# Two units of maxima, one key projection and one load are moved within the strip of a windowed-attention kernel

## The chip, the cores and the metric

The kernel runs on one core of a Trainium2 chip. The time is the device time of one execution in microseconds, and the kernels are compared by the median of their runs; lower is better.

## The reference, cut to what matters

Each pixel block of 8 x 8 queries attends to a 14 x 14 window of keys around it (HALO-style attention), 8 heads of 32 channels, on a normalised input, and the input is added to the result:

```python
xh = group_norm(x)                                  # x: (8, 256, 96, 96), 32 groups
q  = einsum('bchw,oc->bohw', xh, q_weight)          # split in 12 x 12 blocks of 8 x 8 pixels
kv = einsum('bchw,oc->bohw', xh, kv_weight)         # padded by 3, windows of 14 x 14
attn = einsum('bnqd,bnkd->bnqk', q, k) * 32**-0.5
attn = softmax(attn + rel_h(q) + rel_w(q), axis=-1) # relative logits from q
out  = x + einsum('bnqk,bnkd->bnqd', attn, v)       # back to (8, 256, 96, 96)
```

## The kernel before, in words

An image is worked off in 12 strips (`t`), each one row of 12 blocks. A strip has 13 steps (`s`), and a `Fori` loop runs the 12 strips, written out, once for each of the 8 images: 96 strips in all. In each step TensorE (PE) forms the scores of one pair of tiles (`scores`, lines 694 and 701), does what the tables put in that step, and multiplies the exponentials that ScalarE made of the scores with the values (`weigh`, line 719).

Two tables put further work into the steps, and all engines walk through them in the same order:

- `PLANS` (from `plan(t)`) holds projection tasks. They are named by kind and indices: ("Q", 2, g, part) queries of strip t+2, ("K", 2, g, half) keys of strip t+2, ("V", ...) and ("W", ...) values, ("B", 1, g, odd) the relative logits of strip t+1, ("N", ahead, half) the transposition of a half of the maxima. "K 11" below is the last half of group 1's keys, ("K", 2, 1, 1). A task goes through one of two PSUM banks `proj`; ScalarE copies the high part (`proj_hi`), VectorE subtracts and writes the low part (`proj_lo`).
- `MAXIMA` maps a step to (ahead, first, last): in that step the units first to last-1 of strip t+ahead. A strip has 24 units (`UNITS`). A unit is 4 matmuls of 256 columns on PE (line 680) into bank `mxb[unit % 2]` and one reduction on VectorE (line 1013). The PE half of unit n waits until the reduction of unit n-2 has left its bank. The first two units of a step stand ahead of the step's tasks, a third one behind them (`units(s, late)`). `AHEAD` is the number of units of the first strip that are done ahead of the loop.

Besides, VectorE ends each pair of blocks with `window(w)`: after steps 3, 5, 7, 9 and 11 windows 0 to 4, and after step 12 window 5. It waits for the last `weigh` of its blocks, takes a reciprocal from PSUM (line 1021) and scales the result (line 1025). `weigh` at an even step may only start on a `pvb` bank when the window that used it before is done. VectorE runs its queue in order, so whatever stands behind a window waits for it.

SyncE writes projected queries, keys (`knat`) and logits to DRAM and loads them back, spread over the heads, in an order that is written out by hand, and it too waits in order. `load_q` fetches the queries of the next strip (three transfers a group); the logits B of step 2 read them (`moved_q`). `load_b` fetches logits into `qs` and `bl`, `load_shift` the maxima into `bl`; both must be there at step 6 of the strip (`moved_b`, `moved_s`). `load_k` fetches keys that are read only from step 6 of the strip after. ScalarE may overwrite `knat` when `store_k` has landed.

Of the kernel before, what the change touches and what calls it, by code (L numbers as in the profile page):

```python
# [17 lines left out]
NB = SIDE // BLOCK  # L18
# [22 lines left out]
def kslot(u):  # L41
    return 4 if u == EDGE else (0, 2, 1, 3)[u % 4]
# [19 lines left out]
def plan(t):  # L62
    steps = [[] for _ in range(TILES)]
    top, edge = t == 0, t == NB - 2
    low = t == NB - 1
    group = t == STATS
    steps[0] = [("V", 0, 3)] + ([("W", 0, 3)] if top else [])
    steps[2] = [("K", 2, 0, 0), ("B", 1, 0, 0)]
    steps[3] = [("N", 0, 1), ("K", 2, 0, 1), ("B", 1, 0, 1)] + ([("G", 0)] if group else [])
    steps[4] = [("V", 1, 0)] + ([("W", 1, 0)] if low else []) + [("B", 1, 1, 0)]  # L70
    steps[5] = ([("Z", 0)] if edge else []) + [("K", 2, 1, 0), ("B", 1, 1, 1)]
    steps[6] = [("Q", 2, 0, 0)] + ([("G", 1)] if group else [])
    steps[7] = [("Q", 2, 0, 1)] + ([("Z", 1)] if edge else [])
    steps[8] = [("V", 1, 1)] + ([("W", 1, 1)] if low else []) + [("Q", 2, 1, 0)]
    steps[9] = [("Q", 2, 1, 1)]
    steps[10] = [("N", 1, 0)]
    steps[11] = [("K", 2, 1, 1)]
    steps[12] = [("V", 1, 2)] + ([("W", 1, 2)] if low else [])
    return steps

# [7 lines left out]
NPRO = len(PRO)  # L88
PLANS = [plan(t) for t in range(NB)]
AT = {}  # L90
_n = 0
# [10 lines left out]
def at(t, task):  # L102

    return NPRO + (AT[t, task] if t >= 0 else AT[NB - 1, task] - TASKS)
# [6 lines left out]
def tiles_of(m):  # L111
# [4 lines left out]


UNITS = [(m, g) for g in range(2) for m in range(6)] + [(m, g) for m in range(6, NB) for g in range(2)]
MAXIMA = {0: (0, 18, 20), 1: (0, 20, 22), 2: (0, 22, 24), 6: (1, 0, 3), 7: (1, 3, 6), 8: (1, 6, 9), 9: (1, 9, 12),
          10: (1, 12, 14), 11: (1, 14, 16), 12: (1, 16, 18)}  # L120
AHEAD = 18


def units(s, late):

    ahead, a, b = MAXIMA.get(s, (0, 0, 0))
    return [(ahead, k) for k in (range(a + 2, b) if late else range(a, min(a + 2, b)))]


def build(nc, x, wq, wk, wv, relr, masks_c, keyhot_c, bhot_c, ident_c, mean8_c, out):  # L130
    ctx = ExitStack()
    with ctx:
# [126 lines left out]
        def _(sp):  # L259
# [17 lines left out]
            def head_rows(mem, k):  # L277
                return mem[:, k, :].rearrange("(h d) c -> d h c", h=GH)

            def store_q(g, number):  # L280
                sp.wait_ge(proj_lo, number + 1)
                sp.sem_inc(passed_sp, 1)
                sp.dma_start(q_mem[g], qnat[:, g]).then_inc(stored_q[g], 16)

            def load_q(par, g, n):
                sp.wait_ge(stored_q[g], n)
                sp.sem_inc(passed_sp, 1)
                for copy, k in enumerate((0, 0, 1)):
                    sp.dma_start(qs[DH * copy:DH * copy + DH, par, GH * g:GH * g + GH, :], head_rows(q_mem[g], k))\
                        .then_inc(moved_q[g], 16)  # L290

            def store_b(g, number):
                sp.wait_ge(proj_lo, number + 1)
                sp.sem_inc(passed_sp, 1)
                sp.dma_start(b_mem[g], qnat[:, g]).then_inc(stored_b, 16)

            def load_b(par, g, n):
                sp.wait_ge(stored_b, n)
                sp.sem_inc(passed_sp, 1)
                sp.dma_start(qs[96:P, par, GH * g:GH * g + GH, :], head_rows(b_mem[g], 0)).then_inc(moved_b[g], 16)  # L300
                sp.dma_start(bl[64 * g:64 * g + DH, par], head_rows(b_mem[g], 1)).then_inc(moved_b[g], 16)

            def store_k(g, number, before):
                if before is not None:
                    sp.wait_ge(moved_k[g], before)
                    sp.sem_inc(passed_sp, 1)
                sp.wait_ge(proj_lo, number + 1)
                sp.sem_inc(passed_sp, 1)
                sp.dma_start(k_mem[g], knat[:]).then_inc(stored_k, 16)

            def load_k(u, g, n):
                sp.wait_ge(stored_k, n)
                sp.sem_inc(passed_sp, 1)
                for copy, k in enumerate((0, 1, 0)):
                    sp.dma_start(ks[DH * copy:DH * copy + DH, GH * g:GH * g + GH, kslot(u), :],  # L315
                                 head_rows(k_mem[g], k)).then_inc(moved_k[g], 16)

            def store_z(g, number):
                sp.wait_ge(proj_lo, number + 1)
                sp.sem_inc(passed_sp, 1)  # L320
                sp.dma_start(z_mem[g], knatz[:]).then_inc(stored_z, 16)

            def load_z(g, n):
                sp.wait_ge(stored_z, n)
                sp.sem_inc(passed_sp, 1)
                for copy, k in enumerate((0, 1, 0)):
                    sp.dma_start(ks[DH * copy:DH * copy + DH, GH * g:GH * g + GH, kslot(EDGE), :],
                                 head_rows(z_mem[g], k)).then_inc(moved_z, 16)

            def store_shift(half, number):  # L330
                sp.wait_ge(proj_hi, number + 1)
                sp.sem_inc(passed_sp, 1)
                for h in range(2):
                    sp.dma_start(s_mem[half].rearrange("g (p h) (m q) -> h (g p) m q", h=2, q=NQ)[h],
                                 nmt[:, half, NQ * h:NQ * h + NQ]).then_inc(stored_s, 16)

            def load_shift(par, half, n):
                sp.wait_ge(stored_s, n)
                sp.sem_inc(passed_sp, 1)
                sp.dma_start(bl[DH:DH + 65:64, par, :, 6 * NQ * half:6 * NQ * half + 6 * NQ], s_mem[half])\  # L340
                    .then_inc(moved_s, 16)
# [26 lines left out]
            with sp.Fori(0, IMGS) as b:  # L368
                p0 = sp.snap(b * TASKS)
                s0 = sp.snap(b * (NB * STEPS))  # L370
                q0 = sp.snap(b * (16 * NB))
                n0 = sp.snap(b * (32 * NB))
                h0 = sp.snap(b * (64 * NB))
                z0 = sp.snap(b * 32)
                k0 = sp.snap(b * (NB * MK))
                for t in range(NB):
                    now, nxt = t % 2, (t + 1) % 2
                    sp.wait_ge(st_done, s0 + (t * STEPS + 1))
                    sp.sem_inc(passed_sp, 1)
                    for g in range(GROUPS):  # L380
                        load_q(nxt, g, q0 + 16 * (t + 2))
                    store_shift(1, p0 + at(t, ("N", 0, 1)))
                    store_k(0, p0 + at(t, ("K", 2, 0, 1)), k0 + (t + 2) * MK)
                    store_b(0, p0 + at(t, ("B", 1, 0, 1)))
                    load_k((t + 2) % NB, 0, n0 + 16 * (2 * t + 5))
                    load_shift(now, 1, h0 + 64 * t + 64)
                    load_b(nxt, 0, n0 + 16 * (2 * t + 3))
                    if t == NB - 2:
                        store_z(0, p0 + at(t, ("Z", 0)))
                    store_b(1, p0 + at(t, ("B", 1, 1, 1)))  # L390
                    if t == NB - 2:
                        load_z(0, z0 + 48)
                    load_b(nxt, 1, n0 + 16 * (2 * t + 4))
                    store_q(0, p0 + at(t, ("Q", 2, 0, 1)))
                    if t == NB - 2:
                        store_z(1, p0 + at(t, ("Z", 1)))
                    store_q(1, p0 + at(t, ("Q", 2, 1, 1)))
                    if t == NB - 2:
                        load_z(1, z0 + 64)
                    store_shift(0, p0 + at(t, ("N", 1, 0)))  # L400
                    load_shift(nxt, 0, h0 + 64 * t + 96)
                    store_k(1, p0 + at(t, ("K", 2, 1, 1)), k0 + (t + 2) * MK)
                    load_k((t + 2) % NB, 1, n0 + 16 * (2 * t + 6))
# [151 lines left out]
        def _(pe):  # L555
# [170 lines left out]
            for k, item in enumerate(PRO):  # L726
                if item[0] == "N":
# [3 lines left out]
                    pe.wait_ge(moved_z, 2 * MZ)  # L731
                    for unit in range(AHEAD):
                        maxima(0, unit, unit)
# [155 lines left out]
        def _(dve):  # L889
# [141 lines left out]
            for k, item in enumerate(PRO):  # L1031
                if item[0] == "N":
                    for unit in range(AHEAD):
                        maxima(0, unit, unit)
# [117 lines left out]
```

## Time and profile before

| | |
|---|---|
| median of 3 runs | 5765.98 us (5764.17 to 5775.97) |
| profiled execution: time, span | 5772.44 us, 5770.8 us |
| busy share: PE, VectorE, ScalarE, GpSimd | 86%, 61%, 42%, 41% |
| granted clock of PE, mean share of full speed | 0.972 |
| DMA | 159 GB/s |

The span runs from the first to the last instruction. PE is the busiest engine; its idle time, and who ends it, is what a change of order can move. Everything else is only as long as it is because it waits for PE, or PE for it. The loop of 96 strips starts at 147.78 us and ends at 5750.4 us of the span, so a strip takes 58.4 us.

### The profile page before, as it was taken

To read this page: it belongs to the slowest core of one execution; us is meant where nothing else is said; L and a number is where in the kernel's file an instruction comes from. 1 tells how busy PE (TensorE), PEld (TensorE's weight loads), DVE (VectorE), ACT (ScalarE), POOL (GpSimd) and SP (SyncE) were. 2 spreads that over 40 slices of the span, in tenths; PEclk is the share of its full clock that TensorE was granted. 3 is DMA by queue.
4 is the path that set the end of the run, shared out by engine and by line. 5 is a ranking of instruction groups with operands and counts; after the bars stand their busy time and mean duration, and the time that the engine had idled before them with its cause. 6 is when DMAs were issued, how large, how long until landed. Compare 5 with 4: busy or idle time off the path is not lost.

```text
span 5770.8 us, 299176 instructions
## 1 busy us (share of the span) xinstructions
PE 4944.2 (86%) x125621; PEld 3465.7 (60%) x125621; DVE 3494.2 (61%) x6212; ACT 2449.4 (42%) x5048; POOL 2344.2 (41%) x2822
## 2 busy tenths in 40 slices
PE   3888888888888888888888888888888888889887
PEld 1666666666566666666566666566666665666665
DVE  3566656666565655666556666566655666556665
ACT  1444444444444444444444444444444444444443
POOL 4334334343334343444334343434343444334443
PEclk8999999999999999999999999999999999999999
DMA  6555455555555554555455555455454555555545
GB/s 208 151 157 169 139 160 166 161 158 148 160 155 173 150 160 140 170 157 168 144 149 169 158 161 154 148 158 169 147 168 143 171 158 161 150 161 167 165 145 148
DMA packets 438447, 915.17 MB, mean 159 GB/s; under 512 B 72538, under 2 KB 282402, under 8 KB 436802
## 3 DMA queue, kind: packets, MB, share of 16 engines
q1 hardware_dynamic: 336610, 587.43, 35.2%
q0 software_dynamic: 100448, 307.89, 17.4%
q8 instruction: 1034, 16.94, 1.3%
q14 instruction: 355, 2.91, 0.2%
HBM read 573.87 MB, written 321.20 MB: 155 GB/s over the span
## 4 chain that ended last, share of the span: by engine, by line
PE 61%; DVE 12%; issue 11%; DMA 9%; SPq 3%; ACT 3%; DVEq 1%; POOL 0%; ACTq 0%; POOLq 0%
PE pvb L719 15%; PE stb L701 8%; PE mxb L680 7%; PE proj L581 7%; PE proj L611 7%; PE proj L599 7%; DVE rr L1021 6%; PE proj L629 6%; PE stb L694 5%; DMA k_mem<-knat 4%; DMA bl<-b_mem 3%; DVE nm L1013 2%; SPq L315 1%; DVE osc L1025 1%; ACT qnat L812 1%
## 5 line engine op out<-in xcount | busy, mean ns | idle before, releaser
L861 ACT ACTIVATE prob<-stb 128x512 f32<-128x512 f32 (+1 forms) x2496 | 1276.8, 562 | 1941.7 <-PE stb L701 1939.4
L1013 DVE TENSOR_REDUCE nm<-mxb 128x2 f32<-128x448 f32 x2322 | 1346.1, 615 | 528.5 <-PE mxb L680 527.7
L532 POOL TENSOR_TENSOR ostage<-osc,ostage 128x256 f32<-128x256 f32 x576 | 420.3, 732 | 2310.9 <-DVE osc L1025 2308.4
L719 PE MATMUL pvb<-prob,vt 128*32 128x64 f32 (+1 forms) x27648 | 1101.7, 244 | 199.8 <-DVE osc L1025 128.1
L719 PE MATMUL pvb<-prob,ones 128*32 128x64 f32 (+1 forms) x27648 | 1080.1, 240 | 60.9 <-issue 60.9
L1021 DVE RECIPROCAL rr<-pvb 128x256 f32<-128x256 f32 x576 | 1005.3, 1745 | 32.7 <-issue 16.9
L680 PE MATMUL mxb<-ks,qs 128*64 128x256 f16 x9288 | 790.7, 281 | 230.8 <-DVE nm L1013 143.7
L719 PEld LDWEIGHTS pvb<-prob,vt 128*32 128x32 f32 x27648 | 698.0, 112 | 406.6 <-issue 246.1
L701 PE MATMUL stb<-qs,ks 128*64 128x128 f16 (+1 forms) x19968 | 787.0, 221 | 63.6 <-issue 63.5
L701 PEld LDWEIGHTS stb<-qs,ks 128*64 128x64 f16 x19968 | 583.3, 112 | 343.4 <-issue 321.0
L719 PEld LDWEIGHTS pvb<-prob,ones 128*32 128x32 f32 x27648 | 743.3, 111 | 71.8 <-issue 70.8
L982 DVE TENSOR_TENSOR knat<-proj,knat 128x448 f16<-128x448 f32 (+1 forms) x392 | 231.4, 591 | 727.8 <-ACT knat L818 727.6
L680 PEld LDWEIGHTS mxb<-ks,qs 128*64 128x64 f16 x9288 | 421.2, 111 | 377.6 <-DVE nm L1013 258.2
L611 PE MATMUL proj<-w_hl,xs 128*128 128x256 f16 x4440 | 563.2, 276 | 3.3 <-issue 2.9
L694 PE MATMUL stb<-bl,bhot 33*64 33x512 f16 (+1 forms) x4992 | 502.9, 390 | 64.2 <-issue 46.6
L629 PE MATMUL proj<-qs,r_hl 96*32 96x48 f16 x24832 | 463.0, 228 | 97.5 <-issue 67.8
L599 PE MATMUL proj<-xs,w_hl 128*128 128x448 f16 (+2 forms) x2460 | 522.4, 351 | 21.3 <-POOLq L470 16.6
L581 PE MATMUL proj<-xs,w_hl 128*128 128x104 f16 (+2 forms) x4116 | 503.3, 272 | 17.4 <-issue 12.5
L629 PEld LDWEIGHTS proj<-qs,r_hl 96*32 96x32 f16 x24832 | 355.4, 103 | 246.3 <-issue 211.1
L839 ACT ACTIVATE vt<-proj 64x512 f32<-64x512 f32 x636 | 376.9, 593 | 296.5 <-PE proj L611 289.8
L999 DVE SCALAR_TENSOR_TENSOR qnat<-proj,masks,qnat 128x384 f16<-128x384 f32 x388 | 239.5, 617 | 409.3 <-ACT qnat L848 402.0
L976 DVE TENSOR_TENSOR qnat<-proj,qnat 128x240 f16<-128x240 f32 (+1 forms) x784 | 268.3, 385 | 361.5 <-ACT qnat L812 361.2
(62 smaller groups left out, 4467.7 us busy)
## 6 DMA issues: line engine op xcount, KB each, us to landing
ks<-k_mem SPq DMA_DIRECT2D x588, 208.0 KB, 3.6
qs<-q_mem SPq DMA_DIRECT2D x582, 192.0 KB, 5.1
k_mem<-knat SPq DMA_DIRECT2D x196, 416.0 KB, 3.0
ostage<-in_x POOLq DMA_DIRECT2D x392, 192.0 KB
q_mem<-qnat SPq DMA_DIRECT2D x196, 384.0 KB, 2.7
b_mem<-qnat SPq DMA_DIRECT2D x194, 384.0 KB, 4.0
schunk<-in_x POOLq DMA_DIRECT2D x384, 192.0 KB, 4.1
out_x<-ostage POOLq DMA_DIRECT2D x384, 192.0 KB, 4.3
```

The lines of the kernel that those rows point to most:

```text
L532: nc.gpsimd.tensor_tensor(here, osc[:, w % 2], here, ALU.add).then_inc(res_done, 1)
L581: mm = nc.tensor.matmul(o[:, :, c:c + c1], w_hl[:, 0, ws, h, P * g:P * g + P], xs[:, xslot(u), ms, h, :, c0 % NQ:c0 % NQ + c1], start=(n = ...
L599: mm = nc.tensor.matmul(bank[:, 0:cols], w_hl[:, 1, ws, h, P * g:P * g + P], px, start=(n == 0), stop=(n == 5))
L611: mm = nc.tensor.matmul(bank[:, CH * i:CH * i + CH], px, w_hl[:, 2, ws, h, :], start=(n == 0), stop=(n == 5))
L629: mm = nc.tensor.matmul(o, r_hl[:, which, :], q, start=(cls == 0), stop=(cls == 2 * BLOCK - 1), skip_group_check=True)
L680: mm = nc.tensor.matmul(o, qs[:, t % 2, h, NQ * m:NQ * m + NQ], tiles, start=True, stop=True, skip_group_check=True)
L694: nc.tensor.matmul(o[g][64 * half:64 * half + 64], bhot[64 * g:64 * g + DH + 1, m % 2, 64 * half:64 * half + 64], bl[64 * g:64 * g + DH + ...
L701: mm = nc.tensor.matmul(o[g][64 * half:64 * half + 64, h].rearrange("p r q -> p (r q)"), ks[:, GH * g + h, slot, NQ * m:NQ * m + NQ], qs[: ...
L719: mm = nc.tensor.matmul(o, v, prob[:, g, h].rearrange("p r q -> p (r q)")[:, c0:c0 + n], start=(blk == m and m % 2 == 0 and g == 0 and kin ...
L861: nc.scalar.activation(prob[:, g, :, r0:r0 + n, :], stb[g][:].rearrange("p (h r q) -> p h r q", h=GH, r=2)[:, :, r0:r0 + n, :], ACT.Exp).t ...
L1013: nc.vector.tensor_reduce(nm[:, m // 6, 2 * g:2 * g + 2, m % 6], windows, axis=AX.XY, op=ALU.max, negate=True).then_inc(max_done, 1)
L1021: nc.vector.reciprocal(rr[:], bank[:, 256:512]).then_inc(dve_step, 1)
```

## The change

Units 18 and 19 leave step 0 and are done in step 12 of the strip before; in their wake the units of steps 10 and 11 go from two to three a step, and `AHEAD` from 18 to 20. K 11 goes from step 11 to step 10. On SyncE `load_k` of group 0 goes behind `load_shift` of half 1 and `load_b` of group 0.

```diff
     steps[9] = [("Q", 2, 1, 1)]
-    steps[10] = [("N", 1, 0)]
-    steps[11] = [("K", 2, 1, 1)]
+    steps[10] = [("N", 1, 0), ("K", 2, 1, 1)]
     steps[12] = [("V", 1, 2)] + ([("W", 1, 2)] if low else [])
...
-MAXIMA = {0: (0, 18, 20), 1: (0, 20, 22), 2: (0, 22, 24), 6: (1, 0, 3), 7: (1, 3, 6), 8: (1, 6, 9), 9: (1, 9, 12),
-          10: (1, 12, 14), 11: (1, 14, 16), 12: (1, 16, 18)}
-AHEAD = 18
+MAXIMA = {1: (0, 20, 22), 2: (0, 22, 24), 6: (1, 0, 3), 7: (1, 3, 6), 8: (1, 6, 9), 9: (1, 9, 12),
+          10: (1, 12, 15), 11: (1, 15, 18), 12: (1, 18, 20)}
+AHEAD = 20
...
                     store_b(0, p0 + at(t, ("B", 1, 0, 1)))
-                    load_k((t + 2) % NB, 0, n0 + 16 * (2 * t + 5))
                     load_shift(now, 1, h0 + 64 * t + 64)
                     load_b(nxt, 0, n0 + 16 * (2 * t + 3))
+                    load_k((t + 2) % NB, 0, n0 + 16 * (2 * t + 5))
```

The changed kernel has one line less ahead of its functions, so the same statement stands one line further up: line 680 there is line 679. The first place is PE in step 10 of a strip, behind the scores: the units' matmuls into `mxb`, the transposition N and the first matmuls of `weigh`. Before:

```order
L680 MATMUL mxb0<-ks,qs 64x2x2x64 x4
L672 REGISTER_ALU
L680 MATMUL mxb1<-ks,qs 64x2x2x64 x4
L561 REGISTER_ALU
L640 MATMUL proj1<-ident,nm 24x128
L708 REGISTER_ALU
L710 REGISTER_ALU
L719 MATMUL pvb0<-prob,vt 32x64 x4
```

The same place in the changed kernel:

```order
L679 MATMUL mxb0<-ks,qs 64x2x2x64 x4
L671 REGISTER_ALU
L679 MATMUL mxb1<-ks,qs 64x2x2x64 x4
L560 REGISTER_ALU
L639 MATMUL proj1<-ident,nm 24x128
L560 REGISTER_ALU
L598 MATMUL proj0<-xs,w_hl 128x384 x6
L671 REGISTER_ALU
L679 MATMUL mxb0<-ks,qs 64x2x2x64 x4
L707 REGISTER_ALU
L709 REGISTER_ALU
L718 MATMUL pvb0<-prob,vt 32x64 x4
```

K 11 (the matmuls with 384 columns) and unit 14 now stand between the transposition and `weigh`; unit 14 uses the bank `mxb0` of unit 12. Step 11 has three units in a row and no projection. The second place is PE in step 0 of a strip. Before:

```order
L701 MATMUL stb0<-qs,ks 64x64 x8
L701 MATMUL stb1<-qs,ks 64x64 x8
L672 REGISTER_ALU
L680 MATMUL mxb0<-ks,qs 64x2x2x64 x4
L672 REGISTER_ALU
L680 MATMUL mxb1<-ks,qs 64x2x2x64 x4
L561 REGISTER_ALU
L611 MATMUL proj0<-w_hl,xs 128x256 x6
```

The same place in the changed kernel:

```order
L700 MATMUL stb0<-qs,ks 64x64 x8
L700 MATMUL stb1<-qs,ks 64x64 x8
L560 REGISTER_ALU
L610 MATMUL proj0<-w_hl,xs 128x256 x6
L707 REGISTER_ALU
```

Units 18 and 19 are gone from it; nothing else moved there. The third place is SyncE's queue between steps 3 and 6, with the stores and loads of keys (`k_mem`), logits (`b_mem`) and maxima (`s_mem`). Before:

```order
L309 DMA k_mem<-knat 128x1664
L293 REGISTER_ALU
L295 DMA b_mem<-qnat 128x1536
L312 ISA
L315 DMA ks<-k_mem 32x4x832 x3
L338 ISA
L340 DMA bl<-s_mem 2x4x384
L298 REGISTER_ALU
L300 DMA qs<-b_mem 32x4x768
L301 DMA bl<-b_mem 32x4x768
```

The same place in the changed kernel:

```order
L308 DMA k_mem<-knat 128x1664
L292 REGISTER_ALU
L294 DMA b_mem<-qnat 128x1536
L337 ISA
L339 DMA bl<-s_mem 2x4x384
L297 ISA
L299 DMA qs<-b_mem 32x4x768
L300 DMA bl<-b_mem 32x4x768
L311 REGISTER_ALU
L314 DMA ks<-k_mem 32x4x832 x3
```

The wait for the stored keys and their three loads now stand behind the loads of maxima and logits.

## Rows read from the trace of the kernel before

**Rows 1.** The page: the engines; the query loads with us to landing.

```profile
PE 4944.2 (86%) x125621; PEld 3465.7 (60%) x125621; DVE 3494.2 (61%) x6212; ACT 2449.4 (42%) x5048; POOL 2344.2 (41%) x2822
...
qs<-q_mem SPq DMA_DIRECT2D x582, 192.0 KB, 5.1
```

**Rows 2.** Waits over the span: us in total, times, longest.

```profile
PE mxb L680 <- DVE nm L1013: 143.7, 141, 1.8
PE pvb L719 <- DVE osc L1025: 128.1, 99, 1.6
...
PE mxb L680 <- DMA bl<-b_mem: 55.4, 42, 2.6
```

**Rows 3.** Groups by form: one of PE's, idle before it and its releasers.

```profile
L694 PE MATMUL stb<-bl,bhot 33*64 33x512 f16 x4224 | 443.9, 407 | 29.9 <-DMA bl<-s_mem 15.6 <-issue 14.2
```

**Rows 4.** Windows, all 96 of step 1: stretch, length, busy times; clock, DMA share, GB/s.

```profile
2371.77:2376.06 4.29, 2.74 (x67) 1.68 (x61) 3.91 (x7) 1.08 (x2) 1.52 (x3) 1.00 1.06 230
...
2964.69:2967.20 2.51, 2.48 (x67) 1.67 (x62) 1.16 (x2) 1.09 (x2) 0.00 (x0) 1.00 0.25 88
...
sum 400.38, PE 277.91 PEld 172.61 DVE 333.77 ACT 104.77 POOL 157.63; mean PE 2.89 PEld 1.80 DVE 3.48 ACT 1.09 POOL 1.64
```

**Rows 5.** PE's timeline, end of step 0 and step 1: start, us, what.

```profile
2369.89 0.61 PE L680 MATMUL mxb<-ks,qs 128*64 128x256 f16 x8
...
2374.18 0.94 PE L680 MATMUL mxb<-ks,qs 128*64 128x256 f16 x8 [1.43 <-DVE nm L1013]
```

**Rows 6.** VectorE's timeline over steps 12 to 1 of that strip.

```profile
2371.25 1.74 DVE L1021 RECIPROCAL rr<-pvb 128x256 f32<-128x256 f32 x1
...
2373.51 2.28 DVE L1013 TENSOR_REDUCE nm<-mxb 128x2 f32<-128x448 f32 x4
```

**Rows 7.** PE's timeline over steps 10 and 11 of the strip before.

```profile
2358.96 0.41 PE L694 MATMUL stb<-bl,bhot 33*64 33x512 f16 x4
...
2361.87 0.32 PE L719 MATMUL pvb<-prob,vt 128*32 128x64 f32 x8 [1.29 <-DVE osc L1025]
...
2363.71 0.60 PE L680 MATMUL mxb<-ks,qs 128*64 128x256 f16 x8
2364.25 1.15 PE L599 MATMUL proj<-xs,w_hl 128*128 128x384 f16 x6
```

**Rows 8.** VectorE's timeline over the same two steps.

```profile
2361.74 1.15 DVE L1013 TENSOR_REDUCE nm<-mxb 128x2 f32<-128x448 f32 x2
2364.14 1.16 DVE L1013 TENSOR_REDUCE nm<-mxb 128x2 f32<-128x448 f32 x2 [1.26 <-PE mxb L680]
```

**Rows 9.** SyncE's timeline, steps 10 to 1 of the same strips.

```profile
2363.55 0.54 SPq L340 DMA_DIRECT2D bl<-s_mem  x1
2366.61 0.33 SPq L309 DMA_DIRECT2D k_mem<-knat  x1
2369.08 1.28 SPq L315 DMA_DIRECT2D ks<-k_mem  x3
2370.68 3.65 SPq L289 DMA_DIRECT2D qs<-q_mem  x6
```

**Rows 10.** SyncE's timeline before step 6 of a strip that waits long.

```profile
2914.30 2.12 SPq L315 DMA_DIRECT2D ks<-k_mem  x3
...
2917.28 0.31 SPq L300 DMA_DIRECT2D qs<-b_mem  x1
```

**Rows 11.** The windows' sum rows of steps 6 and 2.

```profile
sum 514.28, PE 414.43 PEld 289.32 DVE 399.72 ACT 167.63 POOL 358.59; mean PE 4.32 PEld 3.01 DVE 4.16 ACT 1.75 POOL 3.74
...
sum 561.73, PE 473.01 PEld 334.22 DVE 218.72 ACT 212.31 POOL 128.42; mean PE 4.93 PEld 3.48 DVE 2.28 ACT 2.21 POOL 1.34
```

**Rows 12.** PE's timeline in step 6 of the first strip.

```profile
178.86 0.41 PE L680 MATMUL mxb<-ks,qs 128*64 128x256 f16 x4 [0.72 <-DVE nm L1013]
```

**Rows 13.** Windows of step 2 in the 8 strips t=0: the longest, the sum.

```profile
3670.92:3678.79 7.87, 5.07 (x168) 3.43 (x164) 2.50 (x4) 2.21 (x4) 3.61 (x7) 1.00 0.51 143
...
sum 53.64, PE 40.10 PEld 27.42 DVE 19.74 ACT 17.69 POOL 20.98; mean PE 5.01 PEld 3.43 DVE 2.47 ACT 2.21 POOL 2.62
```

## The prediction

> **What bounds the kernel now.** The page comes first: PE is busy for 86% of the span and the next engine for 61% [rows 1]. So the time is PE's work plus PE's idle time, and a change that only reorders work is worth what it does to that idle time. The view of waits says who ends it, and three waits of PE stand near this change [rows 2]: units of maxima that wait for a reduction (143.7 us), `weigh` that waits for the scaled output of a window (128.1 us), and the first units of a strip that wait for `bl<-b_mem` (55.4 us). To these come 15.6 us before the scores, for the load of the maxima [rows 3].
>
> The windows view, asked for all 96 stretches of one step at a time, says where these waits are. Step 1 takes 400.4 us in all; a usual one 4.29 us with PE busy for 2.74, but one of 2.51 us is there too, with PE busy for 2.48 [rows 4]. The timeline shows why: unit 20 starts after 1.43 us idle, released by VectorE [rows 5]. On VectorE window 5 (reciprocal from 2371.25) stands ahead of the reductions of units 18 to 21, which follow without a gap from 2373.51 [rows 6]. Unit 20 needs the bank of unit 18, so it starts 0.07 us after the first of these reductions, and unit 21 is held in the same way by the second. In step 10, `weigh` sits idle for 1.29 us until window 3 is through [rows 7].
>
> **The change part by part.** All prices are for a strip, and 96 strips make the sum.
>
> *Step 0.* Two units leave. Eight of their matmuls are followed by the next work 0.54 us after their start (2363.71 to 2364.25) [rows 7]. That is -0.54 us, times 96: -52 us. The two units also covered ScalarE's exponentials. Those of step 0 are of half size and a projection still stands between scores and `weigh`, so I add nothing.
>
> *Step 1.* Units 18 and 19 are now reduced in step 12, ahead of window 5, so units 20 and 21 find their banks free. I take the 2.51 us of the unstalled row for every strip [rows 4]: 96 x 2.51 = 241 us against 400.4, so -159 us. This is the largest term. Only PE starts these two units early; their reductions come after window 5 as before, and the next that needs them is unit 22, in step 2. In the times of these rows window 5 ends at 2373.5, where the first of four reductions starts [rows 6], and unit 20 would be reduced by 2374.1; step 2 would begin 0.54 + 1.78 us earlier than at 2376.06 and come to unit 22 some 0.8 us later, at 2374.5. No new wait, with 0.4 us to spare.
>
> *Step 10.* K 11 (1.15 us busy [rows 7]) now fills most of the 1.29 us in which PE sat idle anyway, so it costs nothing there. But unit 14 stands behind it and needs the bank of unit 12, and that reduction comes only after window 3. The pair of reductions starts at 2361.74 and takes 1.15 us [rows 8], so the first ends at about 2362.33 and unit 14 starts at 2362.40. A unit alone takes between 0.27 (half of 0.54) and 0.41 us [rows 12]; I take 0.34, so `weigh` starts at 2362.74 and not at 2361.87: +0.87 us. PE is idle there for about 0.9 us still. What is late next is all of step 11.
>
> *Step 11.* K 11 is gone (-1.1 us), unit 17 is added (+0.34), and it has nothing to hide behind: it needs the reduction of unit 15, which starts 0.43 us after that unit (2363.71 to 2364.14 [rows 7, 8]) and takes 0.6, so unit 17 can start 1.1 us after unit 15 and not 0.54: +0.56 us idle. Sum -0.20. Steps 10 and 11 together: +0.67, times 96: +64 us. The bounds: with no wait at unit 17 +10 us; if the low halves of K 11 hold unit 14's reduction past unit 16's turn, up to 0.3 us more, +93 us.
>
> *Query loads.* They now stand behind store and load of K 11 on SyncE: `k_mem` store at 2366.61, loads at 2369.08, queries from 2370.68 [rows 9]. The third query load of group 0 is issued about 1.2 us later and takes 5.1 us [rows 1], so it lands at 2377.0; B in step 2 starts about 2.6 us into that step (scores 0.8, units 0.54, keys 1.2, an estimate by [rows 7]), at 2378.6. This 1.6 us of slack is the cover that steps 0 and 1 give. In the changed kernel B comes at 2378.6 + 0.67 - 0.54 - 1.78 = 2377.0, so the cover would be used up. But K 11 is projected earlier: its low part is written at about 2363.4, in place of 2366.5, `load_shift` ends at 2364.1 and the store follows at once, 2.4 us earlier. Then the queries are there at about 2374.6. I take 0.
>
> *Logits ahead of keys.* Before, SyncE issues three key loads from 2914.30 and `load_b` only at 2917.28 [rows 10], 2.98 us later. Now it waits for the logits' store instead, which was issued right behind that of the keys and so lands between 2914.3 and 2917.2; I take the middle, 1.5 us earlier. PE waits 55.4 us for this load and 15.6 us for the maxima's, whose load also gets ahead [rows 2, 3]. Most single waits are under 1.5 us, so some 65 of 71 us go. But behind them is another: a step 6 without a DMA wait holds its third unit for 0.72 us, for window 1 [rows 12]. The 36 or so strips that wait now would pay it: -26. Left: about -40 us, between 0 and -71. The key loads are read a strip later, so they cost nothing.
>
> *The clock.* PE is busy for 2.89 us of a step 1 on average, but 2.74 in a usual one at full clock [rows 4]: in some strips the granted clock falls to its lower level (1.2 of 2.4 GHz) after PE's wait. What that costs inside step 1 is in the term above. The low stretches run on into step 2 and occur in step 6 too; without the waits some go. By the 0.15 us of step 1 I take -10 us. The Trainium skill ("TensorE: Matmul & The Clock Gate", "HAM oscillation — how this bites in real kernels") says that PE's waits for data throttle it again and that the next work runs cold. By that, all low stretches behind these waits go, which is worth more than my 10 us; the trace agrees as to where they begin, and their number after the change is for the next profile.
>
> *PE's instruction feed.* PE also idles with nothing to wait for in the profile ("issue"), most where small matmuls are dense. In step 2 it is idle for 561.7 - 473.0 us in 96 strips [rows 11], of which 13.5 in the 8 strips t=0 [rows 13]: 1.69 us each there, 0.85 in the others. In strips t=0 step 1 has no wait [rows 4], so it may be that this wait lets the feed run ahead. If every strip went to 1.69 us, that is +74 us; the loop's jump back just ahead of them explains it too. I take a third: +25 us. The Trainium skill ("Runtime: NRT & Kernel Launch", "Instruction fetch mechanics") says that blocks of instructions are fetched ahead and mostly hidden, but that a taken branch breaks this. By that the excess of t=0 is the jump's alone, the +25 is 0, and the time would be 5570; the rows allow both.
>
> *Ahead of the loop.* Two more units, 0.6 us each: +1 us.
>
> **Sum.** -52 - 159 + 64 - 40 - 10 + 25 + 1 = -171 us. The profiled execution took 5772.4 us, so 5601; its ratio, 0.970, on the median of 5766.0 gives 5595 us.
>
> **The rivals.**
> 1. *The feed eats more.* Idle "issue" time grows in all dense steps, not in step 2 alone: +74 us in step 2 in place of 25 and as much again in steps 3 to 5 would be +123 more: 5640 to 5715. For it: the rows of t=0. Against it: the branch.
> 2. *The logits' load gains nothing* (its store lands as late as before's issue), or steps 10 and 11 are at their upper bound: 5625 to 5665.
> 3. *More than summed:* the clock hardly falls any more and the loads clear all of step 6: 5545 to 5570.
> 4. *Slower.* The feed again, as the one mechanism: every strip's step 2 takes the 7.87 us of the longest at t=0 [rows 13], against a mean of 5.85 [rows 11]: +2.02 x 96 = +194 us in place of 25, and the time is 5764, no change; from 1.8 us more a strip on it decides for slower. Against it: the other strips t=0 show 6.7 us on average.
> 5. *The change does not do what it says:* the wait of unit 20 has another last releaser behind VectorE (the exponentials) and stays. The 2.51 us row speaks against it.
>
> **How the numbers follow.** The sum's own case (5570 to 5630) gets 0.60, rival 1 0.14, rival 2 0.10, rival 3 0.08, rival 4 0.04, rival 5 0.04. The range must leave out no more than 2 in 10: 5560 to 5660. The measurement tells 0.2%, 12 us, from no change; only rivals 4 and 5 come near it: faster 0.93, same 0.03, slower 0.04.
>
> **What would show it.** Right: in the profile after, step 1 at about 2.5 us without a wait of the `mxb` units, step 10 longer by 0.9 us with the idle time now ahead of unit 14 (released by VectorE's reductions), a gap of 0.56 us ahead of the third unit of step 11, the wait for `bl<-b_mem` under 15 us, and none for `qs<-q_mem`. Wrong: "issue" idle time up by far more than 25 us, a wait of B for queries, or step 6 as long as before.

## The result, and the profile after

| | before | changed |
|---|---|---|
| median in the comparison | 5770.98 us | 5707.59 us (5702.48 to 5726.6, 4 runs) |
| ratio | | 0.9897 (95% interval 0.9878 to 0.9916) |
| profiled execution's span | 5770.8 us | 5700.9 us |
| granted clock, mean | 0.972 | 0.973 |

The changed kernel is about 1% or 63 us faster; 171 us had been forecast, and the time lies outside the range of 5560 to 5660 us. The two profiled spans differ by 69.9 us. The figures below come from those two and from one profile of each experiment.

The view of waits after, for PE (the numbers of lines are one lower than in [rows 2]):

```profile
PE mxb L679 <- DVE nm L1012: 177.6, 256, 1.1
PE pvb L718 <- issue: 162.3, 126, 3.7
PE stb L700 <- issue: 115.9, 82, 3.7
...
PE mxb L679 <- DMA bl<-b_mem: 32.5, 34, 2.3
```

The wait of `weigh` for a window (128.1 us in [rows 2]) is gone from the top, but the units' wait for reductions did not go: it has moved from step 1 (112 us before, none now) to steps 10 and 11 (82 and 48 us). The rows with "issue" have grown. Summed over all rows of this view in which PE waits for "issue", it was 343 us before and is 425 us after; a second profile of each kernel gave 320 and 396. The difference is nearly the same in both pairs, 76 and 82 us, and two profiles of one kernel are 23 to 29 us apart, so differences under 30 us in this sum say nothing. (The expectations below give it for the loop alone, 339 and 420 us; the text gives it for the whole span.)

The trace also tells what "issue" is here. Queue q8 brings instructions, in 1034 blocks of 16 KB in either kernel. Of PE's "issue" waits of over 0.3 us in the loop, 267 before and 323 after, 90% and 93% end between 2.2 and 3.0 us after the last transfer of such a block began; of moments taken at random in the loop, 15% and 14% lie so. So PE stood there, nearly always, for instructions that were fetched late. This is what "feed" means below.

The windows view over the 96 stretches of steps 0 to 6, 8, 10 and 11 after, in this order (the sum of the lengths stands first):

```profile
sum 216.68, PE 205.17 PEld 149.10 DVE 84.86 ACT 173.79 POOL 19.01; mean PE 2.14 PEld 1.55 DVE 0.88 ACT 1.81 POOL 0.20
...
sum 261.21, PE 249.94 PEld 167.95 DVE 228.26 ACT 104.50 POOL 41.73; mean PE 2.60 PEld 1.75 DVE 2.38 ACT 1.09 POOL 0.43
...
sum 585.23, PE 472.55 PEld 327.66 DVE 273.09 ACT 212.92 POOL 248.92; mean PE 4.92 PEld 3.41 DVE 2.84 ACT 2.22 POOL 2.59
...
sum 456.04, PE 425.95 PEld 294.13 DVE 105.06 ACT 221.27 POOL 292.81; mean PE 4.44 PEld 3.06 DVE 1.09 ACT 2.30 POOL 3.05
...
sum 532.08, PE 444.79 PEld 357.21 DVE 295.26 ACT 284.14 POOL 492.38; mean PE 4.63 PEld 3.72 DVE 3.08 ACT 2.96 POOL 5.13
...
sum 531.83, PE 444.65 PEld 291.46 DVE 180.13 ACT 217.28 POOL 471.15; mean PE 4.63 PEld 3.04 DVE 1.88 ACT 2.26 POOL 4.91
...
sum 479.53, PE 395.83 PEld 283.23 DVE 409.06 ACT 166.61 POOL 312.17; mean PE 4.12 PEld 2.95 DVE 4.26 ACT 1.74 POOL 3.25
...
sum 553.23, PE 523.83 PEld 397.17 DVE 407.70 ACT 290.34 POOL 75.69; mean PE 5.46 PEld 4.14 DVE 4.25 ACT 3.02 POOL 0.79
...
sum 463.36, PE 381.20 PEld 249.35 DVE 452.74 ACT 164.56 POOL 69.18; mean PE 3.97 PEld 2.60 DVE 4.72 ACT 1.71 POOL 0.72
...
sum 314.21, PE 265.68 PEld 179.96 DVE 204.87 ACT 104.20 POOL 0.00; mean PE 2.77 PEld 1.87 DVE 2.13 ACT 1.09 POOL 0.00
```

The same view of the kernel before for steps 0, 3, 4, 5, 8, 10 and 11, whose rows have not stood yet:

```profile
sum 252.67, PE 251.91 PEld 177.40 DVE 178.25 ACT 173.30 POOL 36.18; mean PE 2.62 PEld 1.85 DVE 1.86 ACT 1.81 POOL 0.38
...
sum 447.67, PE 425.71 PEld 295.09 DVE 105.32 ACT 221.42 POOL 320.80; mean PE 4.43 PEld 3.07 DVE 1.10 ACT 2.31 POOL 3.34
...
sum 517.87, PE 442.79 PEld 354.61 DVE 299.85 ACT 284.48 POOL 481.36; mean PE 4.61 PEld 3.69 DVE 3.12 ACT 2.96 POOL 5.01
...
sum 517.65, PE 436.80 PEld 288.75 DVE 182.28 ACT 217.45 POOL 456.75; mean PE 4.55 PEld 3.01 DVE 1.90 ACT 2.27 POOL 4.76
...
sum 518.93, PE 514.28 PEld 393.63 DVE 399.83 ACT 290.69 POOL 77.59; mean PE 5.36 PEld 4.10 DVE 4.16 ACT 3.03 POOL 0.81
...
sum 381.53, PE 255.03 PEld 187.08 DVE 366.07 ACT 117.53 POOL 70.37; mean PE 2.66 PEld 1.95 DVE 3.81 ACT 1.22 POOL 0.73
...
sum 331.53, PE 331.53 PEld 215.52 DVE 148.27 ACT 151.34 POOL 0.00; mean PE 3.45 PEld 2.24 DVE 1.54 ACT 1.58 POOL 0.00
```

So, with [rows 4] and [rows 11]: step 0 is 36 us shorter, step 1 139, step 6 35; step 10 is 82 us longer and step 11 17 shorter, as forecast; but step 2 is 24 us longer and step 8, of which the prediction said nothing, 34. Steps 3 to 5 together are 37 us longer. Steps 2 to 5 have 64 us more of "issue" idle time, which is all of their 60 us.

PE's timeline in steps 10 and 11 of one strip after shows the two new waits where they were expected, for 0.85 and 0.51 us:

```profile
2557.70 1.14 PE L598 MATMUL proj<-xs,w_hl 128*128 128x384 f16 x6
2559.69 0.41 PE L679 MATMUL mxb<-ks,qs 128*64 128x256 f16 x4 [0.85 <-DVE nm L1012]
...
2562.98 0.41 PE L679 MATMUL mxb<-ks,qs 128*64 128x256 f16 x4 [0.51 <-DVE nm L1012]
```

Two questions are left open: why do steps 2 to 5 take 60 us more although PE does the same work there, and what lengthens step 8? There are three theories for the first. Theory 1: PE's wait in step 1 let the feed of its instructions catch up, and without it the feed is late. Theory 2: the change moved PE's instructions against the blocks in which they are fetched. Theory 3: the moved transfers slow the fetches.

### The profile page after: what moved, and what is told of

It is laid out like the page before. It is cut to its first block and busy times, and to the rows that moved or that the text cites. A ratio compares the mean times of both kernels' runs of the same rounds, so it can differ in the third digit from the quotient of the medians.

```text
span 5700.9 us, 299194 instructions
## 1 busy us (share of the span) xinstructions
PE 4932.4 (87%) x125629; PEld 3455.2 (61%) x125629; DVE 3491.4 (61%) x6214; ACT 2448.1 (43%) x5048; POOL 2342.4 (41%) x2822
## 3 DMA queue, kind: packets, MB, share of 16 engines
q8 instruction: 1034, 16.94, 1.3%
## 5 line engine op out<-in xcount | busy, mean ns | idle before, releaser
L598 PE MATMUL proj<-xs,w_hl 128*128 128x448 f16 (+2 forms) x2460 | 530.5, 354 | 24.8 <-POOLq L469 16.6
```

The lines of the kernel that those rows point to most:

```text
L598: mm = nc.tensor.matmul(bank[:, 0:cols], w_hl[:, 1, ws, h, P * g:P * g + P], px, start=(n == 0), stop=(n == 5))
```

## The experiments

Each was compared with the kernel before on its own chip, so the ratios are to be compared, and not the medians.

### The maxima alone, without K 11 and without SyncE's new order

```diff
-MAXIMA = {0: (0, 18, 20), 1: (0, 20, 22), 2: (0, 22, 24), 6: (1, 0, 3), 7: (1, 3, 6), 8: (1, 6, 9), 9: (1, 9, 12),
-          10: (1, 12, 14), 11: (1, 14, 16), 12: (1, 16, 18)}
-AHEAD = 18
+MAXIMA = {1: (0, 20, 22), 2: (0, 22, 24), 6: (1, 0, 3), 7: (1, 3, 6), 8: (1, 6, 9), 9: (1, 9, 12),
+          10: (1, 12, 15), 11: (1, 15, 18), 12: (1, 18, 20)}
+AHEAD = 20
```

> The table of maxima and AHEAD alone; K 11 stays in step 11, SyncE's order is that of before. If the profile of after is read rightly, steps 0 and 1 fall as they did there (by about 36 and 139 us), and steps 10 and 11 rise by more than the 64 us there, since PE sits idle in step 10 again and K 11's 1.1 us stands in step 11: about +115 us. The query loads stay behind the late store of K 11: if they use up their slack, B in step 2 waits for qs<-q_mem for more than 20 us in all; if the slack was larger than I reckoned, under 5 us. The instruction feed: both theories (it runs ahead during waits; it depends on where blocks of instructions end) let issue idle time rise as in after, from 339 to about 420 us. Time about 5750 to 5790 us.

Measured: ratio 1.0285 (1.0255 to 1.0316): 2.9% slower, far more than expected. Step 1 falls as in the changed kernel, but two covers are gone. The queries come too late for B in step 2 (from the view of waits):

```profile
PE proj L629 <- DMA qs<-q_mem: 74.9, 51, 2.7
```

And in step 10, without K 11 in front, PE is idle for 1.82 us. Its timeline there, in one strip:

```profile
2775.93 0.64 PE L680 MATMUL mxb<-ks,qs 128*64 128x256 f16 x4 [1.82 <-DVE nm L1013]
```

The window over the stretch in which that wait ends (the last three figures are granted clock, DMA share and GB/s):

```profile
2775.74:2779.16 3.42, 3.23 (x78) 2.24 (x80) 1.29 (x3) 0.00 (x0) 0.40 (x1) 0.50 0.06 13
```

The clock is at 0.50, its lower level of 1.2 GHz: in this run it falls in step 10 or 11 of 47 of the 96 strips, with the 1.29 us of idle time of before in 1 (in 4 in the second profile of that kernel), and with the 0.85 us of the changed kernel in none. The mean granted clock of the run is 0.953. In sum steps 10 and 11 took 899 us, against 713 before. The Trainium skill ("TensorE: Matmul & The Clock Gate", "HAM oscillation — how this bites in real kernels") says that PE's waits throttle it again so that the next work runs cold. The trace agrees for the waits of 1.82 us, in half of the strips; after those of 1.29 us the clock fell in hardly any. So the expectation that steps 10 and 11 rise by 115 us was wrong (186), and K 11's move is worth almost 4% of the time to these maxima (the kernel with both, below, has a ratio of 0.9902), as a cover of two things. "Issue" idle time is 400 us, up as in the changed kernel.

### SyncE's order alone

```diff
                     store_b(0, p0 + at(t, ("B", 1, 0, 1)))
-                    load_k((t + 2) % NB, 0, n0 + 16 * (2 * t + 5))
                     load_shift(now, 1, h0 + 64 * t + 64)
                     load_b(nxt, 0, n0 + 16 * (2 * t + 3))
+                    load_k((t + 2) % NB, 0, n0 + 16 * (2 * t + 5))
```

> SyncE's order alone, maxima and K 11 as before. The wait for bl<-b_mem at step 6 (51 us) and bl<-s_mem (16 us) go nearly wholly. Theory A: the key loads that are pushed back now delay store and load of group 1's logits, and a wait for them appears at step 8 (28 us in after, 4 before), which gives back most: net -20 to 0 us. Theory B: the step 8 wait of after comes from PE arriving earlier, not from the order: then it stays under 8 us here, and the net is -40 us. Issue idle time as before (339 us, within 20).

Measured: ratio 1.0007 (0.9989 to 1.0024), no change. The windows' sums of steps 6 and 8:

```profile
sum 495.32, PE 404.79 PEld 285.77 DVE 413.03 ACT 167.85 POOL 319.34; mean PE 4.22 PEld 2.98 DVE 4.30 ACT 1.75 POOL 3.33
...
sum 562.68, PE 525.52 PEld 397.91 DVE 405.83 ACT 290.68 POOL 80.79; mean PE 5.47 PEld 4.14 DVE 4.23 ACT 3.03 POOL 0.84
```

Step 6 gains 19 us (514 before) and step 8 loses 44 (519 before): the order moves a wait from the logits of group 0 to those of group 1. PE's program and its arrival at step 6 are those of before, so theory A of the expectation holds. Whether the key loads' data or their 1.3 us on SyncE's queue are in the way is not shown. One expectation was missed: "issue" idle time is 381 us, 38 above the first profile of before and 61 above the second, with all of PE's program as it was; half of it or more stands in step 6 (55 us against 27 and 24), whose wait for logits is gone. So part of what a DMA wait took comes back as "issue" too.

### The changed kernel with SyncE's order of before

```diff
+                    load_k((t + 2) % NB, 0, n0 + 16 * (2 * t + 5))
                     load_shift(now, 1, h0 + 64 * t + 64)
                     load_b(nxt, 0, n0 + 16 * (2 * t + 3))
-                    load_k((t + 2) % NB, 0, n0 + 16 * (2 * t + 5))
```

> The changed kernel with SyncE's order of before. Theory A (order delays group 1's logits): step 8's wait for bl<-b_mem falls from 28 us to under 10, step 6's waits come back (60 us or more, as PE now comes earlier), the time is within 25 us of after (5708). Theory B (PE's earlier arrival): step 8's wait stays near 28 us, and the time is 35 to 60 us above after. Issue idle stays at about 420 us in both if it has to do with PE's program; if the moved transfers slow the fetches of instructions, it falls towards 339.

Measured: ratio 0.9902 (0.987 to 0.9934), the same as the changed kernel's 0.9897. Step 6 takes 506 us (480 in the changed kernel) and step 8 520 (553): the same exchange. So all of the gain comes from the maxima and K 11. "Issue" idle time is 404 us, 21 less than after's 425, which is within what two profiles differ by, and still 61 above before's 343. So theory 3, as far as it means SyncE's order, explains little of the changed kernel's rise, though the order alone raised it by 38 us or more in the run above.

### Window 5 behind units 18 and 19 on VectorE alone

```diff
                 u0 = dve.snap(b * (2 * NB))
+
+                def last(t):
+                    w = WINDOWS - 1
+                    window(w, w0 + (WINDOWS * t + w), s0 + (STEPS * t + STEPS), d0 + (WINDOWS * t + w))
...
                         for ahead, unit in units(s, False):
                             maxima((t + ahead) % NB, unit, m0 + (24 * t + 24 * ahead + unit))
+                        if t and s == 0:
+                            last(t - 1)
...
-                    w = WINDOWS - 1
-                    window(w, w0 + (WINDOWS * t + w), s0 + (STEPS * t + STEPS), d0 + (WINDOWS * t + w))
+                    if t == NB - 1:
+                        last(t)
```

> Before, with one change on VectorE alone: from strip 1 of each image on, window 5 stands behind the reductions of units 18 and 19 in its queue, not ahead of them. PE's, ScalarE's and SyncE's programs are those of before, instruction for instruction. Step 1's wait goes as in after (about -140 us there), with no price in steps 10 and 11; window 5 ends some 1.2 us later, so unit 22 in step 2 may wait 0.2 us for unit 20's reduction (up to +25 us). Theory 1 (PE's wait in step 1 lets the instruction feed catch up): issue idle time rises from 339 to 390 us or more although PE's program is the same. Theory 2 (it rises only because blocks of instructions end elsewhere in the program): it stays at 339 within 20. Time: 5650 to 5675 us by theory 2, 5690 to 5720 by theory 1.

Measured: ratio 0.994 (0.992 to 0.996), about 35 us faster. The windows' sums of steps 1 and 2:

```profile
sum 242.15, PE 238.45 PEld 160.62 DVE 221.33 ACT 104.64 POOL 13.13; mean PE 2.48 PEld 1.67 DVE 2.31 ACT 1.09 POOL 0.14
...
sum 633.99, PE 487.41 PEld 325.70 DVE 322.90 ACT 212.67 POOL 270.51; mean PE 5.08 PEld 3.39 DVE 3.36 ACT 2.22 POOL 2.82
```

Step 1 loses all of its wait, 158 us, with PE's program as it was, and step 2 gives 72 of them back, steps 3 and 5 another 79. Part of it are query loads (35 us, K 11 being late here); "issue" idle time is 396 us against 343, with every instruction of PE in its old place. That is against theory 2, and the time, 5731 us by the ratio, is above what both theories gave. The 158 us that were taken from step 1 are worth 35.

### The changed kernel, PE's instructions put back in place

```diff
                         scores(t, s)
+                        if t == 0 and s == 0:
+                            for _ in range(18):
+                                pe.sem_inc(passed_pe, 1)
```

> The changed kernel with 18 sequencer-only instructions more in PE's program, once an image, in step 0 of strip 0, so that PE's instructions of steps 1 to 9 of every strip stand where they stood in before, counted from the loop's start. They cost PE some 10 us of the time themselves. Theory 2 (the rise of issue idle time comes from where blocks of instructions end): outside step 0, it falls from 384 us towards 310 to 330. Theory 1 (it comes from the waits that are gone) and theory 3 (from the moved transfers): it stays at 384 within 25, though its place by strip may change.

Measured: ratio 0.9895 (0.9857 to 0.9934); "issue" idle time 438 us over the span. In the 96 strips without step 0 it is 387 us, and 384 in the changed kernel. The idle time moved between steps (step 2 lost 30 us of it, steps 4 and 7 gained 21) but its sum did not fall. Theory 2 is refuted.

### K 11 in step 10 with window 5 late

```diff
-    steps[10] = [("N", 1, 0)]
-    steps[11] = [("K", 2, 1, 1)]
+    steps[10] = [("N", 1, 0), ("K", 2, 1, 1)]
```

The base is the kernel with window 5 late; the maxima and SyncE's order are those of before.

> Before with two changes: window 5 behind the reductions of units 18 and 19 on VectorE (the run before of that kind), and K 11 in step 10. Maxima and SyncE's order are those of before. If K 11 costs nothing where PE sat idle for 1.3 us, step 10 stays at 382 us and step 11 falls from 332 by about 100 us (1.08 us a strip); if the query loads were what K 11's place gave, the wait for qs<-q_mem falls from 35 us to under 5 and step 2 by more than that. Both: 5600 to 5635 us, faster than after. If instead the instruction feed eats every wait that is taken away, issue idle goes over 450 us and the time stays above 5660.

Measured: ratio 0.9798 (0.9771 to 0.9825), which on the 5766 us shown first is 5650 us: faster than the changed kernel, but not by what was expected. Step 10 stays at 382 us and step 11 falls to 241, by 91 us; `qs<-q_mem` falls to 10 us. K 11 in step 10 costs nothing as long as no unit stands behind it, as in this table of maxima. "Issue" idle time is 409 us.

### The keys' load behind both groups' logits

```diff
                     store_b(0, p0 + at(t, ("B", 1, 0, 1)))
-                    load_k((t + 2) % NB, 0, n0 + 16 * (2 * t + 5))
                     load_shift(now, 1, h0 + 64 * t + 64)
...
                     load_b(nxt, 1, n0 + 16 * (2 * t + 4))
+                    load_k((t + 2) % NB, 0, n0 + 16 * (2 * t + 5))
```

The base is the kernel of the run before.

> The kernel of the run before this, with the load of group 0's keys behind the load of group 1's logits on SyncE (before: ahead of group 0's logits). If the keys' transfers are what delays logits, the waits for bl<-b_mem go at step 6 and at step 8 (together under 8 us, against about 45), and the time falls by 20 to 40 us against it. If the waits' end only hands the time to the instruction feed or to window 1 (0.72 us a strip), it falls by less than 10 us.

Measured: ratio 0.9748 (0.9723 to 0.9772). Against 0.9798 the order is worth about 0.5%, 29 us; the intervals just touch, so this gain is likely and no more. The waits for `bl<-b_mem` are 24 us in all, 19 of them at step 8, where under 8 in all had been expected. The same edit on the changed kernel:

> The changed kernel with the load of group 0's keys one place further back, behind the load of group 1's logits. If in the changed kernel the keys hold up group 1's logits, step 8's wait falls from 28 us to under 5 and step 6 stays short: 5670 to 5695 us, against 5708. If step 8's wait has another reason, it stays.

Measured: ratio 0.9842 (0.981 to 0.9874), against 0.9897. The intervals just overlap, so a gain of half a per cent is likely, no more. Step 6 falls to 459 us (480 in the changed kernel), but step 8 stays at 564 (553): of its wait 21 of 28 us are left. So the keys are only a part of step 8's wait. The traces part the two causes. Counted from the start of step 3, on average over the strips, SyncE issues the load of group 1's logits after 19.6 us before, 20.5 in the changed kernel, 20.4 with SyncE's order alone and 19.6 here; PE begins step 8 after 25.4, 25.3, 25.2 and 24.8 us. In the changed kernel the load goes 0.9 us later; here it goes at its old time, but PE comes 0.6 us earlier.

### The wait put back

```diff
                         scores(t, s)
+                        if s == 1:
+                            pe.wait_ge(win_done, w0 + (WINDOWS * t + HEAD))
```

> The changed kernel with one wait put back: in step 1, behind the scores, PE waits until window 5 of the strip before is done, which it is about 0.85 us after PE comes there. Everything else is as in after. Theory 1 (PE's wait in step 1 lets the feed of instructions catch up): issue idle time falls from 420 by 30 to 50 us, and the time rises by only 35 to 55 us (5740 to 5765). If the feed had nothing from that wait: issue idle stays at 420 within 15, and the time rises by the whole 80 us or more (5785 or more).

Measured: ratio 0.9871 (0.9827 to 0.9916). The wait is there, and it costs nothing that the intervals tell. The view of waits:

```profile
PE pvb L718 <- issue: 118.1, 112, 3.2
PE mxb L679 <- DVE osc L1026: 108.0, 88, 1.4
PE stb L700 <- issue: 62.2, 65, 1.8
```

The windows' sums of steps 1, 2 and 3:

```profile
sum 369.20, PE 257.12 PEld 176.93 DVE 282.46 ACT 104.19 POOL 92.43; mean PE 2.68 PEld 1.84 DVE 2.94 ACT 1.09 POOL 0.96
...
sum 496.99, PE 450.85 PEld 322.16 DVE 217.77 ACT 212.84 POOL 194.33; mean PE 4.70 PEld 3.36 DVE 2.27 ACT 2.22 POOL 2.02
...
sum 433.24, PE 413.05 PEld 288.75 DVE 110.41 ACT 220.30 POOL 308.36; mean PE 4.30 PEld 3.01 DVE 1.15 ACT 2.29 POOL 3.21
```

Step 1 is 108 us longer than in the changed kernel, step 2 is 88 shorter and step 3 23. "Issue" idle time over the span is 330 us, where the changed kernel has 425 and before had 343. The mean granted clock rises from 0.973 to 0.980, and PE's busy time in step 2 falls by 22 us. Theory 1 holds, and more strongly than I had it: I expected 35 to 55 us of the wait to remain. Part of the gain is the clock, and the wait is not all that counts: before has one of the same size there (112 us) and yet 83 us of "issue" idle time in step 2, where this kernel has 45 and the changed kernel 107. Why it is so low here is not shown.

### The spread of the profile's own figures

The kernel before and the changed kernel, each profiled once more, unaltered:

> The kernel before once more, for the spread of the profile's own figures: issue idle time 339 us in the first profile, 71 us of waits for bl at step 6, 4 us at step 8. If they differ by more than 20 us here, differences of that size between two profiles say nothing.

> The changed kernel once more, for the same purpose: issue idle time 420 us in the first profile, 3 us of waits for bl at step 6, 28 at step 8. If the rise of issue idle time is real, it is again above 390 us while the kernel before stays under 370.

Measured: 5751.67 and 5694.47 us, one run each on one chip. "Issue" idle time 320 and 396 us; waits for `bl` at step 8 5 and 31 us. The signs and sizes of the first pair are seen again: steps 2 to 5 are 66 us longer in this pair and 60 in the first.

### The fastest kernel without the edit that takes the wait away

This is before with K 11 in step 10 and group 0's keys behind group 1's logits, and nothing else.

> Before with K 11 in step 10 and group 0's keys behind group 1's logits on SyncE; the maxima and VectorE's order are those of before, so PE's wait in step 1 stays (about 112 us). It is the fastest kernel so far (0.975 of before) without the one edit that takes that wait away. If a wait in step 1 costs nothing because the feed of instructions and the clock give it back in the steps behind it, the time is within 0.5% of that kernel (ratio 0.972 to 0.980), with issue idle time near 330 us against 422 there. If the wait costs what it lasts, the ratio is 0.990 or more.

Measured: ratio 0.9697 (0.9665 to 0.9728), 5598 us, the fastest of all and somewhat below what had been expected. It keeps PE's wait in step 1, and is no slower than the kernel with the same two edits that has lost this wait, and likely faster (0.9748; the intervals just overlap). The windows' sums of steps 1, 2 and 5:

```profile
sum 408.97, PE 284.95 PEld 175.85 DVE 336.52 ACT 105.44 POOL 160.93; mean PE 2.97 PEld 1.83 DVE 3.51 ACT 1.10 POOL 1.68
...
sum 523.29, PE 464.67 PEld 329.64 DVE 211.82 ACT 212.29 POOL 135.19; mean PE 4.84 PEld 3.43 DVE 2.21 ACT 2.21 POOL 1.41
...
sum 456.14, PE 421.51 PEld 283.02 DVE 156.78 ACT 217.47 POOL 402.58; mean PE 4.39 PEld 2.95 DVE 1.63 ACT 2.27 POOL 4.19
```

The kernel with window 5 late has 259, 619 and 536 us there: it saves 150 us in step 1 and loses 176 in steps 2 and 5. "Issue" idle time is 297 us here and 427 there. PE's wait in step 1 costs nothing, then; the idle time that K 11 fills in step 10 was real time, as 91 us in step 11 show. Steps 2 to 5 are another 118 us shorter than before's; how much of this is K 11's and how much the keys', no run tells.

This run and the one of the keys last on the changed kernel (0.9842) differ in the table of maxima and `AHEAD` alone. So the pair prices the main edit of the change by itself: it makes the kernel 1.45% or about 84 us slower, with intervals well apart. By steps, from the two profiles:

| move of the maxima alone | us in 96 strips |
|---|---|
| step 0 | -34 |
| step 1 | -149 |
| steps 2 to 5 | +147 |
| steps 10 and 11 | +155 |
| the others | -34 |

## Why the prediction was wrong, point by point

- **Step 0, -52 us:** measured -36. A usual strip's step 0 takes 1.95 us and not 1.85 (2.39 before, less 0.54). The 0.1 us shows as no wait in the profile. I had called ScalarE's exponentials a cover and added nothing; that they are what holds `weigh` is likely, not shown.
- **Step 1, -159 us:** measured -139 in its own stretch. The mechanism is right: no unit waits there any more. Of the 20 us above 96 x 2.51, 9 are "issue" idle time and most of the rest is PE's own work at a lower clock (250 us busy against 96 x 2.48 = 238), in 7 strips in which the clock had fallen before.
- **Steps 10 and 11, +64 us:** measured +64 (+82 and -17). Unit 14 waits 0.85 us, unit 17 0.51. The forecast for each of the two waits (0.9 and 0.56 us) and their sum held.
- **Query loads, 0:** right (no wait of note), and the run with the maxima alone shows the cover and its price: 75 us of waits without K 11's move.
- **Logits ahead of keys, -40 us:** step 6 did fall by 35, but step 8 rose by 34. This is the second step that failed: I priced the edit by what happens at step 6 and wrote that "the key loads are read a strip later, so they cost nothing", without asking who stands behind them on the queue. SyncE's order alone gives a ratio of 1.0007.
- **The clock, -10 us:** its mean hardly moved (0.972 and 0.973). The clock no longer fell in step 1 (22 falls before, none after), but it fell 39 times in steps 2 to 5, where it had fallen 23 times, above all in step 5 (19 and 9).
- **The instruction feed, +25 us:** this is the first step that failed. I took a third of the excess of the strips t=0, in step 2 alone, and let the jump of the loop explain the rest. Steps 2 to 5 became 60 us longer; "issue" idle time rose by 76 and 82 us in the two pairs of profiles. And this is a net figure: the move of the maxima alone lengthens steps 2 to 5 by 147 us. With the wait of step 1 put back, steps 2 and 3 fall by 111 us, "issue" idle time falls by 95 us, and the time does not rise. The Trainium skill ("Runtime: NRT & Kernel Launch", "Instruction fetch mechanics") has the fetches mostly hidden, by which this term would be 0. Here they were not all hidden even before (343 us of "issue" idle time), and less so when PE's wait was gone (425 us).

The miss of 101 us between forecast and profiled change adds up as follows: step 0 +16, step 1 +20, the logits +39, feed and clock together +45 (60 measured in steps 2 to 5 against 25 - 10), steps 7, 9 and 12, which were not priced, -19.

The working added up waits as if each lasted on its own: -159 us for the one in step 1. Three pairs of runs add or remove this wait alone, one on PE and two by the place of window 5 on VectorE. In two its removal is worth nothing or less than nothing (0.9871 with it and 0.9897 without; 0.9697 with it and 0.9748 without). In the third, on the kernel before, it is worth 0.6% or 35 us, about a fifth of the 158 us that step 1 lost, with 31 us more of waits for queries. The wait was a place where the feed caught up, and taking it away moved the idle time to steps 2 to 5.

Rival 1 had this mechanism, and its range of 5640 to 5715 us holds the result, so its chance of 0.14 was too low. But that the time lies in its range is partly luck: it priced steps 2 to 5 at +148 us in place of 25, where 60 were measured, and the misses of the logits and of steps 0 and 1 made up for the rest.

Where, then, does the 1% come from? The maxima alone give a ratio of 1.0285, with K 11 0.9902, and with SyncE's order 0.9897. So K 11 brings all of the gain, the moved maxima cost time, and the order is worth nothing that can be told. With K 11 and the keys last in place the maxima still cost about 84 us: they save 34 + 149 us in steps 0 and 1, but lose 155 us in steps 10 and 11 and 147 us in steps 2 to 5. (The forecast of +64 us for steps 10 and 11 held because it also counts K 11's leaving step 11.) By these numbers K 11 should have moved without the maxima.

What stays open: by what the feed is bound. It may be that the fetches gain a lead during the wait, or that other transfers end in it and leave them the way; both would fit, and no run separates the two.

## What to carry to other kernels

Taking away a wait of the busiest engine saves what it lasts less what comes back as idle time elsewhere, and this can be all of it: before a dense stretch of small matmuls a wait can be the time in which instructions arrive. The test is cheap: put the wait back alone, or take it away alone by another engine's order. Before a load is moved back in a hand-written queue, ask whose load stands behind it, and fill idle time that is there (K 11 in step 10) before making idle time elsewhere.

## What was not expected of the hardware

With PE idle for 1.29 us in step 10 the granted clock fell in 1 of 96 strips there, with 1.82 us in 47 of 96. That, with 75 us of late queries, made the kernel with the moved maxima 2.9% slower than before, only because K 11's cover was missing. And PE's "issue" idle time, which looks like a property of its program, is 297 us in one kernel and 427 us in another with the same instructions on PE in the same order; only the place of window 5 in VectorE's queue differs.
